# Attention over 8,704 keys in one sweep or two, with weight rounding, convolution taps and split products rearranged

**Trace summary.** How to read it: one execution, slowest core, us unless ns; L and a number is a source line. 1 busy time by engine, 2 the same in 40 slices (tenths; PEclk the granted TensorE clock), 3 DMA queues, 4 the chain that set the end, 5 groups by cost and what they waited for, 6 DMA issues and landing times.

```text
span 3278.9 us, 40982 instructions
## 1 busy us (share of the span) xinstructions
PE 2828.0 (86%) x14184; PEld 1962.2 (60%) x14184; DVE 1689.9 (52%) x2250; ACT 1153.7 (35%) x2418; POOL 669.2 (20%) x695
## 2 busy tenths in 40 slices
PE   8999887566432899999999999999968799999999
PEld 6888666122111666666666656666556677887885
DVE  4444353899887455666666666666544322122121
ACT  2222243333141454555455555555533111111110
POOL 4555210677300111111111111111100000000000
PEclk9999899878756999999999999999989799999999
DMA  3223124000201000000000000000011346656651
GB/s 141 78 101 103 34 65 170 9 7 6 103 0 51 26 14 14 14 13 14 14 14 14 14 14 13 14 25 2 1 52 52 106 145 211 216 198 212 215 197 52
DMA packets 126143, 224.91 MB, mean 69 GB/s; under 512 B 18200, under 2 KB 50968, under 8 KB 118336
## 3 DMA queue, kind: packets, MB, share of 16 engines
q1 hardware_dynamic: 125392, 214.61, 19.2%
q10 hardware_dynamic: 624, 8.45, 0.6%
HBM read 221.93 MB, written 1.11 MB: 68 GB/s over the span
## 4 chain that ended last, share of the span: by engine, by line
PE 42%; issue 16%; ACT 3%; POOL 3%; DVE 2%; POOLq 0%; DMA 0%; ACTq 0%; DVEq 0%; SPq 0%
PE ps L1713 7%; PE ps L2186 7%; PE ps L1715 7%; PE ps L1714 7%; PE ps L1949 4%; PE ps L2215 3%; PE ps L1937 3%; PE ps L1930 3%; ACT probs L985 2%; POOL xT_lo L691 2%; PE ps L2233 1%; ACT pT L1000 1%; PE ps L2162 1%; POOL acc L722 0%; DVE neg_chunk L1460 0%
## 5 line engine op out<-in xcount | busy, mean ns | idle before, releaser
L985 ACT ACTIVATE probs<-ps,neg_new 128x512 f32<-128x512 f32 x544 | 367.4, 683 | 73.9 <-DVE neg_new L1463 50.6
L1460 DVE TENSOR_REDUCE neg_chunk<-ps 128x2 f32<-128x1024 f32 x272 | 332.5, 1222 | 41.8 <-PE ps L1930 38.0
L1937 PE MATMUL ps<-ident,probs 128*128 128x128 f32 x2176 | 287.3, 275 | 46.3 <-ACT pT L1000 35.0
L1937 PEld LDWEIGHTS ps<-ident,probs 128*128 128x128 f32 x2176 | 245.7, 141 | 92.0 <-issue 65.2
L1482 DVE COPY pT<-ps 128x512 f32<-128x512 f32 x272 | 186.9, 687 | 171.1 <-PE ps L1937 169.7
L1949 PE MATMUL ps<-pT,values 128*64 128x512 f32 x1088 | 263.2, 605 | 0.8 <-DVE pT L1482 0.8
L1807 PE MATMUL ps<-read,ident 128*128 128x512 f32 x256 | 159.6, 762 | 109.8 <-DVE read L1280 109.7
L2186 PEld LDWEIGHTS ps<-xgT,rgu 128*128 128x128 f32 x2048 | 238.4, 192 | 7.4 <-issue 2.0
L2186 PE MATMUL ps<-xgT,rgu 128*128 (+1 forms) x2048 | 236.4, 274 | 1.8 <-issue 1.8
L663 POOL TENSOR_TENSOR drive<-x_conv,bc_all 128x1024 f32<-128x1024 f32 x64 | 192.8, 3013 | 200.6 <-PE ps L1715 122.6
L1689 DVE TENSOR_TENSOR r_act<-ps,r_gate 128x160 f32<-128x160 f32 x64 | 20.8, 325 | 355.3 <-ACT r_gate L1122 355.3
(11 more groups left out here) (366 smaller groups left out, 6295.7 us busy)
## 6 DMA issues: line engine op xcount, KB each, us to landing
rgu<-in_L_ffn_rg SPq DMA_DIRECT2D x32, 1024.0 KB, 5.1
rgu<-in_L_ffn_ru SPq DMA_DIRECT2D x32, 1024.0 KB, 7.3
rd<-in_L_ffn_rd SPq DMA_DIRECT2D x32, 1024.0 KB, 5.6
ctxT_raw<-in_ctx_T SPq DMA_DIRECT2D x16, 1024.0 KB, 4.9
ctx_raw<-in_ctx SPq DMA_DIRECT2D x16, 1024.0 KB, 7.1
xn<-in_ctx SPq DMA_DIRECT2D x16, 1024.0 KB, 4.8
bc_all<-bc_rows ACTq DMA_DIRECT2D x4, 2048.0 KB, 7.0
w_raw<-in_w_T SPq DMA_DIRECT2D x8, 1024.0 KB, 11.1
```

Of the source, the lines that this page charges most:

```text
L985: nc.scalar.activation(probs[:, qt % 2, h], ps[:, qt % 2 * 2 + h], ACT.Exp, bias=neg_new[:, p % 2, qt, h:h + 1], accum_out=row_sum[:, p % ...
L1460: nc.vector.tensor_reduce(neg_chunk[:, p % 2, qt], ps[:, qt % 2 * 2:qt % 2 * 2 + 2], AX.X, ALU.max, negate=True).then_inc(s4_chunkmax.sem, 1)
L1937: done = nc.tensor.transpose(ps[:, 4 + e, kt * P:(kt + 1) * P], probs[:, qt % 2, e, kt * P:(kt + 1) * P], ident[:])
```

**Old kernel.**

| what | value |
| --- | --- |
| time, median of 3 | 3292.53 us (3288.74 to 3294.02) |
| the profiled execution, its own time and its span | 3280.58 us, 3278.9 us |
| mean granted TensorE clock | 0.938 of full speed |
| TensorE matmul busy over the span | 2828.0 us (86%) |
| VectorE, ScalarE, GpSimd busy | 1689.9, 1153.7, 669.2 us |
| stretch 100 to 356 us (first stage): TensorE and VectorE busy | 256.00 and 114.59 of 256 us |
| stretch 850 to 1060 us (third stage): TensorE and VectorE busy | 69.13 and 158.41 of 210 us |
| stretch 1300 to 2100 us (fourth stage): TensorE, VectorE, ScalarE busy | 762.97, 491.56, 407.07 of 800 us |
| first similarity matmul of the fourth stage, in the chain of waits | 1107.31 us |
| remainder of a key block, VectorE line 1430, 128x512 | 691 ns |

**Reference program.**

```python
x = x + L0_xattn(layernorm(x), ctx, ctx)       # gelu(x @ ctx.T) @ ctx, ctx has 8192 rows
x = x + L0_attn(layernorm(x), ...)             # state-space scan, not changed
x = x + L0_ffn(layernorm(x), w1, conv_w, conv_b, w2)
x = x + L1_xattn(ctx, layernorm(x), ...)       # keys: the 8192 ctx rows and the 512 latents
x = x + L1_attn(...)
x = x + L1_ffn(...)

def L0_ffn(x, w1, conv_w, conv_b, w2):
    h = bit_linear(x, w1)                      # act_quant(x) @ weight_quant(w1).T
    h = silu(depthwise_conv1d(h, conv_w, conv_b))   # 3 taps
    return bit_linear(h, w2)
def act_quant(x):
    scale = 127.0 / clip(max(abs(x), -1), 1e-05)
    return clip(round(x * scale), -128, 127) / scale
def weight_quant(w):
    scale = 1.0 / clip(mean(abs(w)), 1e-05)
    return clip(round(w * scale), -1, 1) / scale

def L1_xattn(x, latents, Wq, Wkv, Wout, gm, bm, gl, bl):
    xn, ln = layernorm(x, gm, bm), layernorm(latents, gl, bl)
    q = ln @ Wq                                # 8 heads of 64
    k, v = split(concat([xn, ln]) @ Wkv, 2)
    sim = (q * 8) @ k.T
    sim = sim - max(sim, -1)
    return softmax(sim) @ v @ Wout
```

**Patch.**

- First stage: ScalarE's queue also loads the third stage's two weight matrices (8 MB); VectorE sums, scales and clips them between its own work, ScalarE rounds them to bf16 and stores them to DRAM. The statistics of each row of `ctx`, for the fourth stage's layernorm, are taken here as well. The loops of ScalarE and VectorE are written out.
- Third stage: it loads the rounded weights (4 MB). The first of the three taps is a ScalarE activation into PSUM, the two others VectorE operations in PSUM; the row maximum is kept block by block; clips that change nothing go.
- Fourth stage, first sweep: layernorm's gain and mean are folded into the projection weights; `ctx` arrives already transposed and is projected without a layernorm; keys and values go to DRAM; one matmul per head takes rough similarities (high parts), and VectorE keeps a running maximum over keys.
- Fourth stage, second sweep: keys and values come back; similarities are computed with keys on the partitions, with one more matmul per head that subtracts the maximum; ScalarE exponentiates 128x1024 at once, scaled by the row's layernorm factor, straight into the operand of the product with the values, which stays in PSUM through the sweep; VectorE adds the probabilities up.
- `product` runs its two cross terms before the main one.

```diff
-            w1_cols, w2_cols = a["w1_T"].rearrange("c p h t n -> c p (h t n)"), a["w2_T"].rearrange("c p h o -> c p (h o)")
-            for c in range(W_CHUNKS):
-                sp.dma_start(w_raw[0][:, c], w1_cols[c]).then_inc(w_loaded[0][c], 16)
-            for c in range(W_CHUNKS):
-                sp.dma_start(w_raw[1][:, c], w2_cols[c]).then_inc(w_loaded[1][c], 16)
+            for s in range(2):
+                sp.wait_ge(wq_stored[s], 16 * W_CHUNKS)
+            for w in range(2):
+                for c in range(W_CHUNKS):
+                    sp.dma_start(w_q[w][:, c], wq_dram[w * W_CHUNKS + c]).then_inc(wq_loaded[w], 16)
...
+            def store_chunk(c, s, keys, rows):
+                sp.wait_ge(*k_hi(c * PAIRS + PAIRS))
+                sp.sem_inc(sp_passed, 1)
+                sp.wait_ge(*k_lo(c * PAIRS + PAIRS))
+                sp.sem_inc(sp_passed, 1)
+                sp.wait_ge(*v_ready(c * KT + KT))
+                sp.dma_start(keys[0], key_hi[:, s].rearrange("p q n -> p (q n)").bitcast(F32)).then_inc(kv_stored[s].sem, 16)
+                sp.dma_start(keys[1], key_lo[:, s].rearrange("p q n -> p (q n)").bitcast(F32)).then_inc(kv_stored[s].sem, 16)
+                sp.dma_start(rows, values[:, s].rearrange("p k n -> p (k n)")).then_inc(kv_stored[s].sem, 16)
...
+            def load_turn(i, s, keys, rows, scales):
+                sp.wait_ge(*s4_pv((i - 1) * (PAIRS * KT)))
+                sp.dma_start(key_hi[:, s].rearrange("p q n -> p (q n)").bitcast(F32), keys[0]).then_inc(kv_loaded[s].sem, 16)
+                sp.dma_start(key_lo[:, s].rearrange("p q n -> p (q n)").bitcast(F32), keys[1]).then_inc(kv_loaded[s].sem, 16)
+                sp.dma_start(values[:, s].rearrange("p k n -> p (k n)"), rows).then_inc(kv_loaded[s].sem, 16)
+                load_scales(scales, s)
...
+            def split_rest(c, s):
+                for j in range(KT):
+                    pool.wait_ge(*cT_split((c - 1) * KT + (j + 1)))
+                    nc.gpsimd.tensor_tensor(cT_lo[:, s, j], cT_raw[:, s, j], cT_hi[:, s, j].bitcast(F32), ALU.subtract).then_inc(cT_rest.sem, 1)
...
+            def weight_work(n):
+                if 1 <= n <= W_CHUNKS:
+                    load_weights(1, n - 1)
+                if 26 <= n < 58 and n % 4 == 2:
+                    c = (n - 26) // 4
+                    act_e.wait_ge(w_shifted, c + 1)
+                    if c >= 2:
+                        act_e.wait_ge(wq_stored[c % 2], 16 * (c // 2))
+                    nc.scalar.activation(w_out[:, c % 2], w_raw[c], ACT.Copy, bias=-MAGIC).then_inc(w_rounded, 1)
+                if 28 <= n < 60 and n % 4 == 0:
+                    c = (n - 28) // 4
+                    act_e.wait_ge(w_rounded, c + 1)
+                    act_e.dma_start(wq_dram[c], w_out[:, c % 2]).then_inc(wq_stored[c % 2], 16)
...
+            for hb in range(HB + 1):
+                if hb < HB:
+                    act_e.wait_ge(h_scaled, hb + 1)
+                    if hb >= 2:
+                        act_e.wait_ge(h_silu, hb - 1)
+                    nc.scalar.activation(ps[:, 2 + hb % 2], pre_conv[:, hb % 2, 0:T], ACT.Identity, scale=conv3_w[:, hb, 0:1],
+                                         bias=conv3_b[:, hb:hb + 1]).then_inc(h_first, 1)
+                if hb:
+                    g = hb - 1
+                    act_e.wait_ge(h_conv, 2 * g + 2)
+                    nc.scalar.activation(hidden[:, g], ps[:, 2 + g % 2], ACT.Silu).then_inc(h_silu, 1)
+                    act_e.wait_ge(h_silu, g + 1)
+                    if g >= 2:
+                        act_e.wait_ge(max_ready, g - 1)
+                    nc.scalar.activation(h_abs[:, g % 2], hidden[:, g], ACT.Abs).then_inc(h_size, 1)
             act_e.wait_ge(diag_sum, 2)
...
+            def split_chunk(c, s, turn, js):
+                for j in js:
+                    if j == 0:
+                        act_e.wait_ge(*cT_loaded[s](turn * 16))
+                        act_e.wait_ge(*v_mm((c - 1) * KT))
+                    nc.scalar.activation(cT_hi[:, s, j], cT_raw[:, s, j], ACT.Copy).then_inc(cT_split.sem, 1)
...
+            def project_act(c, s, turn, stores, follows):
                 for p in range(PAIRS):
...
+                    keys_hi(c, s, p, stores)
+                    if follows:
+                        split_chunk(c + 1, 1 - s, turn, (p,))
+                    values_out(c, s, p)
...
+            def exps(i, c, first):
+                for p in range(PAIRS):
+                    for kt in range(KT):
+                        n = (i * PAIRS + p) * KT + kt
+                        act_e.wait_ge(*s4_sim(n + 1))
+                        if not (first and p == 0):
+                            act_e.wait_ge(*s4_pv(n - 3))
+                            act_e.wait_ge(*s4_sum(n - 3))
+                        act_e.sem_inc(act_passed, 1)
+                        nc.scalar.activation(pT[:, kt], ps[:, kt % 2 * 2:kt % 2 * 2 + 2], ACT.Exp,
+                                             scale=rs_all[:, bass.ds(c * KT + kt, 1)]).then_inc(s4_exp.sem, 1)
...
+                nc.vector.bn_stats(ctx_st[:, m % 2], ctx_raw[:, m // GROUP % 2, m % GROUP]).then_inc(s1_stat, 1)
...
+                dve.wait_ge(s1_stat, n + 1)
+                dve.sem_inc(dve_passed, 1)
+                nc.vector.bn_aggr(ctx_mv[:, m % 2], ctx_st[:, m % 2]).then_inc(s1_aggr, 1)
...
+                dve.wait_ge(s1_aggr, n + 1)
+                dve.sem_inc(dve_passed, 1)
+                nc.vector.tensor_scalar(ctx_ve[:, bass.ds(n, 1)], ctx_mv[:, m % 2, 1:2], LN_EPS, None, ALU.add).then_inc(s1_var, 1)
+            def weight_work(n):
+                if 4 <= n < 4 + 2 * W_CHUNKS:
+                    c = n - 4
+                    dve.wait_ge(w_loaded[c // W_CHUNKS][c % W_CHUNKS], 16)
+                    nc.vector.tensor_reduce(w_sum[:, c:c + 1], w_raw[c], AX.X, ALU.add, apply_absolute_value=True).then_inc(w_abs, 1)
+                if n == 4 + 2 * W_CHUNKS:
+                    dve.wait_ge(w_abs, 2 * W_CHUNKS)
+                    nc.vector.tensor_reduce(w_col[:], w_sum[:].rearrange("p (w c) -> p w c", w=2), AX.X, ALU.add).then_inc(w_abs, 1)
+                if n == 22:
+                    dve.wait_ge(w_total, 1)
+                    link(dve, nc.vector.tensor_scalar(w_mean[:], ps[:, 0, 0:2], 1.0 / (DH * D), 1e-5, ALU.mult, ALU.max))
+                    link(dve, nc.vector.reciprocal(w_scale[:], w_mean[:]))
+                if 24 <= n < 56 and n % 4 == 0:
+                    c = (n - 24) // 4
+                    w = c // W_CHUNKS
+                    nc.vector.tensor_scalar(w_raw[c], w_raw[c], w_scale[:, w:w + 1], 1.0, ALU.mult, ALU.min).then_inc(w_clipped, 1)
+                if 25 <= n < 57 and n % 4 == 1:
+                    c = (n - 25) // 4
+                    dve.wait_ge(w_clipped, c + 1)
+                    nc.vector.tensor_scalar(w_raw[c], w_raw[c], -1.0, MAGIC, ALU.max, ALU.add).then_inc(w_shifted, 1)
...
+                nc.vector.tensor_scalar(xq_s[:, tt], xn[:, tt], t_scale[:, 0, tt:tt + 1], MAGIC, ALU.mult, ALU.add).then_inc(xq_shifted, 1)
...
+            def largest(g):
+                dve.wait_ge(h_size, g + 1)
+                if g:
+                    dve.wait_ge(max_ready, g)
+                    nc.vector.tensor_tensor(col_max[:], col_max[:], h_abs[:, g % 2], ALU.max).then_inc(max_ready, 1)
+                else:
+                    nc.vector.tensor_copy(col_max[:], h_abs[:, 0]).then_inc(max_ready, 1)
+            for hb in range(HB + 1):
+                if hb < HB:
                     dve.wait_ge(h_product, hb + 1)
...
+                if hb:
+                    g = hb - 1
+                    dve.wait_ge(h_scaled, g + 1)
+                    dve.wait_ge(h_first, g + 1)
...
-            dve.wait_ge(h_silu, HB)
-            nc.vector.tensor_reduce(col_max[:], hidden[:].rearrange("p b t -> p t b"), AX.X, ALU.max,
-                                    apply_absolute_value=True).then_inc(max_ready, 1)
+                        if j == 2:
+                            dve.wait_ge(h_conv, 2 * g + 1)
+                        nc.vector.scalar_tensor_tensor(ps[:, 2 + g % 2], pre_conv[:, g % 2, j:j + T], conv3_w[:, g, j:j + 1],
+                                                       ps[:, 2 + g % 2], ALU.mult, ALU.add).then_inc(h_conv, 1)
+                if hb >= 2:
+                    largest(hb - 2)
+            largest(HB - 1)
...
-                dve.wait_ge(hq_scaled, c + 1)
-                nc.vector.tensor_scalar(part, part, -128.0, 127.0, ALU.max, ALU.min).then_inc(hq_clipped, 1)
...
+            for dt in range(DT):
+                nc.vector.scalar_tensor_tensor(wkv_raw[:, dt], ps[:, 0:2].rearrange("p b n -> p (b n)"), -1.0 / D, wkv_raw[:, dt],
+                                               ALU.mult, ALU.add).then_inc(w_centred.sem, 1)
...
+            def keys_lo(c, s, hp):
+                dve.wait_ge(*k_hi(c * PAIRS + (hp + 1)))
```

(167 more changed lines are left out.)

842 lines of the change are left out of this document (344 added, 498 removed).

**Forecast.** It let the fourth stage decide, TensorE setting the second sweep's step: 1,062 us there, about 235 less; third stage 60 less, first some 8 lost. It predicted 3,005 us, 2,925 to 3,110 in 8 of 10 cases.

**Effect.** Change in run time: -8.6%.

The kernel after the change takes 3008.61 us (median of 4 runs, 3006.83 to 3011.64) against 3290.8 us before on the same terms: a ratio of 0.9143, 95% interval 0.9127 to 0.9158. The profiled execution took 3009.2 us, its span 3007.4 us; the two spans differ by 271.5 us.

What follows compares the result with a forecast made beforehand.

Steps and rivals of the forecast that it cites:

- the attention stage: Fourth stage: the new form's terms sum to 1,062 us against about 1,300 us, about 235 us less.
- That TensorE sets the step: Fourth stage: old step of 4.82 us with TensorE busy 763 of 800 us; new second-sweep step has 1.87 us of TensorE.
- The old attention's loop: Fourth stage before the change: 272 steps from 1107 us on make about 1,300 us.
- The first sweep: Fourth stage: 7.3 us per head pair and chunk, TensorE 6.5 and VectorE 6.1 waiting for each other; 64 make 467 us.
- The second sweep: Fourth stage: 1.87 us of TensorE a step, 1.93 us with waits, 525 us for 272 steps.
- The turning of the maxima: Fourth stage, after the first sweep: 40 us, an estimate, for the last chunk's maxima and the turned shifts.
- Folding the weights and the longer end: Fourth stage: these cost some 30 us.
- The third stage: Sums and rounding leave, column maximum is spread over the blocks, clips go: an estimated gain of 60 us.
- The first stage: TensorE is full and VectorE half free, so moved work should hide; some 8 us lost to loads at the start.
- That the order changes nothing: Split product: the order of its cross terms changes nothing.
- The strongest way to a slower kernel: Both attention sweeps: VectorE's maximum and sum take twice the figure, 12 us a pair, 3 a step; 3,580 us; slower 0.03.

**Why the prediction was right, and which terms were off.**

I predicted 3,005 us (2,925 to 3,110) and 3008.6 us was measured. The range held the time with room to spare. That the figure came within 3.6 us is partly luck, since errors in opposite directions met: the attention stage gave 41 us less than I had put down, and the third stage 16 us more, the first 6 us more, the other stages 4 us more, while the medians lie 10.7 us further apart than the two profiled spans from which these stages are read.

**The main cause.** The time fell in the attention stage: 1372.4 us became 1178.8, 193.6 of the 271.5 us by which the two profiled spans differ. The first kernel's attention step took 4.7 us, in which TensorE turned probabilities by eight transposes and then needed them back from two other engines. In the second sweep ScalarE writes the exponentials in the layout that the product with the values reads, so that TensorE neither turns nor waits: its chain of waits is TensorE alone, 1.95 us a step. Putting eight transposes a step back into that sweep, with nothing waiting for them, made the stage 306.2 us longer and the kernel 3316.1 us, more than the whole gain. By an estimate from the distances on the chains, the new form takes eight transposes of probabilities (1.05 us) and two of `ctx` rows and results (0.30 us) from a step and adds two pairs of similarity matmuls (0.46 us): 0.89 us less TensorE work, 242 us in 272 steps. The old loop was 264.6 us longer than the two sweeps together (1282.5 against 486.8 and 531.1), so most of that is work taken from TensorE. No run takes the other parts of the new form, such as `ctx` arriving already transposed, out one by one.

**That TensorE sets the step was right for the second sweep and only half right for the old loop.** I read the old step as TensorE's, busy 763 of 800 us, and listed only its operations. With six of the eight transposes taken out of the old kernel, 214 us by their price, it took 3218.87 us instead of 3291.47, only 72.6 us less: TensorE then stood waiting for exponentials, copies and the low part of the next chunk, and its granted clock fell to 0.95 in the same stretch. So taking transposes out of the old loop would not have given the gain. That the new form gave it because nothing has to return within a step is read from its chain of waits; no run changes that alone. The forecast did not suffer, since it took the old step's measured length and built only the new one from prices.

**The old attention's loop**, put at 1,300 us, ran from 1107.3 to 2389.8 us: 1282.5. 17.5 us of the forecast gain were not there to be had, because a step took 4.82 us in the stretch that I read and 4.72 us over the whole loop.

**The first sweep**, put at 467 us, took 486.8 (1051.4 to 1538.2). I put the pair of heads at 7.3 us and it took 7.55 to 7.6. TensorE's matmuls are 6.4 us of it at the distances on the chain; 0.8 us goes where 128-row products and 64-row similarities take turns, and some 0.35 us waits for VectorE's maxima. With VectorE's key remainder cut to one column the pair took 7.19 us in a stretch without waits for VectorE, and the kernel 2997.99 us. I had charged the whole gap to waits; 0.8 us of the 1.15 is TensorE's own. The running maximum itself was 1.28 us against my 1.35.

**The second sweep**, 525 us forecast, took 531.1 (1572.5 to 2103.6): a step is four pairs of similarity matmuls and one key block at the chain's distances, 1.87 us, and 0.08 us more. The turning of the maxima between the sweeps took 34.3 us (40 forecast).

**Folding the weights and the longer end**, 30 us forecast, cost 36.7. The way from the stage's start to the loop grew from 68.2 to 88.2 us, and the end from 21.7 to 38.4, where four VectorE reciprocals of 128x512 at 3.35 us each lie on the chain of waits. Together the stage gave 193.6 us where I had 235 (my own terms add up to 238).

**The third stage** gave 75.7 us where I had 60. By the starts of its parts, 43.4 us came before the first product (62.4 to 19.0 us from the stage's start, since summing, scaling and rounding no longer stand there), 20.3 us up to the scaling of the hidden rows (71.5 to 51.2, where the column maximum no longer stands alone), and 12.7 us between that scaling and the second product (18.5 to 5.8). The last I had hardly counted: the second product now starts when the first of four blocks of hidden rows is rounded, where it waited for all four, and a clip of each block is gone.

**The first stage** was to lose 8 us to the extra loads. Its first layernorm did start 7.7 us later (6.5 to 14.2 us), its input landing after 13.3 us instead of 5.7 with the weights' loads in flight beside it, but the stage ended only 1.8 us later, since its matmuls came closer: 1,132 instead of 1,110 in 256 us, with all the added work on VectorE. That the moved work hides was right; why the distance fell is open. It is not the order of the split product: the kernel after with the old order keeps 1,132 and takes 3009.9 us, and the kernel before with the new order has 1,111 and takes 3291.9 us. **That the order changes nothing** was right.

**The strongest way to a slower kernel**, VectorE's running maximum and sum at twice my figure, did not come: they took 1.28 and 1.23 us, and in the second sweep VectorE was busy 251 of 400 us. (The 3,580 us that I named for it should read some 3,600 by its own terms.)

**What to carry to other kernels.**

In this case work on the busiest engine showed at its full price where nothing had to come back to that engine within the step, and at less than half of it where something had; price an old form by its measured step and a new one by distances on the chain, and look for what must return before calling an engine the limit. Two passes over the data can be cheaper than one with a running maximum, if the second pass lets every engine write what the next one reads. When several edits come together, take the stages' handover points from the trace first: they separate most of the edits without a run.

**What the runs showed of the hardware.**

- The distance between 128x128x512 float32r matmuls in a full stream is not one number: 0.231 us in the first stage before and 0.226 after, at a granted clock of 1.00 in both. The Trainium skill, "TensorE: Matmul & The Clock Gate", section "Back-to-back issue gap", states 216 ns as the isolated gap for 512 columns and about 131 ns in a real stream; the first is near what these traces show, and no stretch read here shows the second.
- Changing between float32r products of 128 rows and pairs of 64 rows cost TensorE about 0.4 us for each there-and-back in the first sweep, at a granted clock of 1.00. In the second sweep, where sixteen similarity matmuls and two key blocks of values take turns, it was about 0.2 us (3.92 us for two steps, against 3.71 at the distances inside each form).
- VectorE's reciprocal of 128x512 from PSUM took 3.35 us, five times an addition of that size from PSUM (0.68 us).
